# A four-layer transformer: a third score bank, one shared bank for all other products, and a later lead in the fourth layer

### Which function is being tuned?

```python
def _L3_attn_ref(x, Wq, bq, Wk, bk, Wv, bv, Wp, bp, bias_table, temperature):
    q = split_heads(x @ Wq + bq)
    k = split_heads(x @ Wk + bk)
    v = split_heads(x @ Wv + bv)
    energy = jnp.einsum('bhqd,bhkd->bhqk', q, k)
    rel = jnp.clip(pos[:, None] - pos[None, :] + (N - 1), 0, bias_table.shape[0] - 1)
    energy = energy + bias_table[rel].transpose(2, 0, 1)[None]
    att = jax.nn.softmax(energy / (scaling * temp), axis=-1)
    out = jnp.einsum('bhqk,bhkd->bhqd', att, v)
    return out.transpose(0, 2, 1, 3).reshape(B, N, C) @ Wp + bp

def _L3_ffn_ref(x, Wr, br, W1, b1, W2, b2):
    scores0 = x[:, 0, :] @ Wr + br
    _, idx = jax.lax.top_k(scores0, 2)
    h = jnp.einsum('bsd,bkde->bkse', x, W1[idx]) + b1[idx][:, :, None, :]
    h = jax.nn.gelu(h, approximate=False)
    o = jnp.einsum('bkse,bkef->bksf', h, W2[idx]) + b2[idx][:, :, None, :]
    return jnp.sum(o, axis=1) / 2

xn = _layernorm(x, axis=-1)
x = x + _L3_attn_ref(xn, ...) + _L3_ffn_ref(xn, ...)
```

### What does the change do?

The score ring of the fourth layer gets bank 0 as its third bank. The lead of every batch but the first, the router's product, and the turns of bank 1 share bank 1 (batch 0's lead, which runs within the third layer, keeps bank 0, and the first score waits until it is emptied). The second MLP product (h1) takes a turn in the score ring, as a guest after step 41. The lead of the next batch comes some ten score steps later in the list of steps. Which bank a name has now depends on the batch, so `fill`, `emptied` and `turns` take the batch too, in all layers, with no effect on the other three.

```diff
+        def turns(L, b, name):
+            return L.turn_first[name] if b.index == 0 and name in L.turn_first else L.turn[name]
...
+        def score_turn(L, n):
+
+            return n + sum(n > guest for guest in L.guests)
+
+        def score_bank(L, b, turn):
+            return L.ST[(b.index * L.st_full.per_batch + turn) % len(L.ST)]
...
             n = g * L.slots + i
-            st = L.ST[n % len(L.ST)]
-            pe.wait_ge(L.st_free.sem, L.st_free.at(b, n + 1 - len(L.ST)))
+            turn = score_turn(L, n)
+            st = score_bank(L, b, turn)
+            if b.index == 0 and n == 0 and L.turn_first:
+                ready(pe, L, b, "v")
+            pe.wait_ge(L.st_free.sem, L.st_free.at(b, turn + 1 - len(L.ST)))
...
-            L = attention_plan(3, False, ["xnT", "k", "q", "v", "merit", "h1"],
-                               ["pt0", "pt1", "h0", "pt2", "pt3", "mix", "aT", "out"],
-                               mx_banks, [bank[5], bank[6]], 8, None, True, copies=NHALF)
+            first = ["xnT", "k", "q", "v"]
+            L = attention_plan(3, False, [], first + ["merit", "pt0", "pt1", "h0", "pt2", "pt3", "mix", "aT", "out"],
+                               mx_banks, [bank[5], bank[6], bank[0]], 8, None, True, copies=NHALF, guests=(GELU_STEP,),
+                               first=first)
...
-                    (-66.0, "center", 0), (-63.0, "scale", 0), (-61.0, "norm", 0), (-60.3, "copy_norm", 0),
-                    (-59.0, "k", 0), (-58.2, "split_k", 0), (-56.4, "split_k_rest", 0),
-                    (-57.0, "q", 0), (-56.3, "split_q", 0), (-54.5, "v", 0), (-53.7, "add_v", 0),
-                    (-45.5 if n else -12.0, "choice", 0), (-44.7 if n else -11.2, "choose", 0),
-                    (40.2, "hidden", 0), (40.3, "hidden", 1), (GELU_STEP + 0.2, "gelu", 0), (GELU_STEP + 0.3, "gelu", 1),
+                    (-57.0, "center", 0), (-54.0, "scale", 0), (-50.6, "norm", 0), (-49.9, "copy_norm", 0),
+                    (-48.8, "k", 0), (-48.0, "split_k", 0), (-46.2, "split_k_rest", 0),
+                    (-47.1, "q", 0), (-46.4, "split_q", 0), (-45.0, "v", 0), (-44.2, "add_v", 0),
+                    (-43.4 if n else -12.0, "choice", 0), (-42.6 if n else -11.2, "choose", 0),
+                    (40.2, "hidden", 0), (GELU_STEP + 0.05, "hidden", 1), (GELU_STEP + 0.2, "gelu", 0), (GELU_STEP + 0.3, "gelu", 1),
...
                 def hidden(pe, L, b, k):
                     pe.wait_ge(L.picked.sem, L.picked.at(b, 16 * 4 * TOP3))
+                    if k == 1:
+                        turn = GELU_STEP + 1
+                        pe.wait_ge(L.st_free.sem, L.st_free.at(b, turn + 1 - len(L.ST)))
+                        pe.matmul(score_bank(L, b, turn)[:], L.w1[:, k, :], xnT[b.index % 3][:], start=True,
+                                  stop=True).then_inc(L.st_full.sem, 1)
+                        return
```

More of the change, by code:

```diff
@@ L246, in signal, with attention_plan @@
             return made_now
-        def attention_plan(n, causal, early, late, mx_banks, st_banks, p_ring, scale, biased=False, copies=1):
+        def attention_plan(n, causal, early, late, mx_banks, st_banks, p_ring, scale, biased=False, copies=1, guests=(),
+                           first=()):
             L = Layer()
@@ L290, in attention_plan @@
             L.kd = nc.dram_tensor(f"k_parts{n}", [NPART, HD, H, T], BF16, kind="Internal").ap()
-            common_signals(L, n, early, late + [f"mr{g}" for g in range(NG)])
+            L.guests = guests
+            common_signals(L, n, early, late + [f"mr{g}" for g in range(NG)], first)
             s = lambda name, k, before=0: signal(name, n, k, before)
@@ L309, in attention_plan, with common_signals @@
             return L
-        def common_signals(L, n, early, late):
+        def common_signals(L, n, early, late, first):
             s = lambda name, k, before=0: signal(name, n, k, before)
@@ L324, in common_signals, with fill, emptied @@
             L.turn = {name: t for t in rings for name in t.names}
-        def turns(L, name):
-            return L.turn[name]
+            L.turn_first = {name: L.early for name in first}
+        def turns(L, b, name):
+            return L.turn_first[name] if b.index == 0 and name in L.turn_first else L.turn[name]
         def take(pe, L, b, name):
-            t = turns(L, name)
+            t = turns(L, b, name)
             pe.wait_ge(t.done.sem, t.count(t.done, b, name, 0))
             return t.bank
-        def fill(L, name, ins):
-            ins.then_inc(turns(L, name).full.sem, 1)
+        def fill(L, b, name, ins):
+            ins.then_inc(turns(L, b, name).full.sem, 1)
         def there(eng, L, b, name):
-            t = turns(L, name)
+            t = turns(L, b, name)
             eng.wait_ge(t.full.sem, t.count(t.full, b, name, 1))
             return t.bank
-        def emptied(L, name, ins):
-            ins.then_inc(turns(L, name).done.sem, 1)
+        def emptied(L, b, name, ins):
+            ins.then_inc(turns(L, b, name).done.sem, 1)
         def ready(eng, L, b, name):
-            t = turns(L, name)
+            t = turns(L, b, name)
             eng.wait_ge(t.done.sem, t.count(t.done, b, name, 1))
@@ L418, in pe_norm @@
                 ins = pe.transpose(bk[:, t * P:(t + 1) * P], xn[b.parity][:, t, :], ident[:])
-            fill(L, "xnT", ins)
+            fill(L, b, "xnT", ins)
         def act_norm(act, L, b):
             bk = there(act, L, b, "xnT")
-            emptied(L, "xnT", act.copy(xnT[b.index % 3][:], bk[:]))
+            emptied(L, b, "xnT", act.copy(xnT[b.index % 3][:], bk[:]))
         def pe_project(pe, L, b, t):
@@ L446, in dve_split_k @@
             link(dve, L, dve.tensor_scalar(L.ks[:, 0, :], bk[:], L.bk[:, 0:1], None, ALU.add))
-            emptied(L, "k", dve.scalar_tensor_tensor(out=L.kr[:], in0=bk[:], scalar=L.bk[:, 0:1],
+            emptied(L, b, "k", dve.scalar_tensor_tensor(out=L.kr[:], in0=bk[:], scalar=L.bk[:, 0:1],
                                                      in1=L.ks[:, 0, :], op0=ALU.add, op1=ALU.subtract))
@@ L464, in act_split_q @@
             act.wait_ge(L.stored.sem, L.stored.at(b, 0))
-            emptied(L, "q", act.activation(L.qs[:, 0, :], bk[:], ACT.Identity, bias=L.bq[:, 0:1]))
+            emptied(L, b, "q", act.activation(L.qs[:, 0, :], bk[:], ACT.Identity, bias=L.bq[:, 0:1]))
         def pool_split_q(pool, L, b):
@@ L479, in dve_v @@
             bk = there(dve, L, b, "v")
-            emptied(L, "v", dve.tensor_tensor(
+            emptied(L, b, "v", dve.tensor_tensor(
                 copy_of(L.Vx, b)[:, :, :, 0:HD], bk[:].rearrange("p (t h d) -> p t h d", t=NT, d=HD),
@@ L594, in act_max_rows @@
             act.wait_ge(L.nmrow.sem, L.nmrow.at(b, 16 * max(g - 1, 0)))
-            emptied(L, f"mr{g}", act.copy(L.nmT[:, g % 2, :], view))
+            emptied(L, b, f"mr{g}", act.copy(L.nmT[:, g % 2, :], view))
+        def score_turn(L, n):
+            return n + sum(n > guest for guest in L.guests)
+        def score_bank(L, b, turn):
+            return L.ST[(b.index * L.st_full.per_batch + turn) % len(L.ST)]
         def pe_scores(pe, L, b, g, i):
@@ L674, in pe_turn_attention @@
                 ins = pe.transpose(bk[:, t * P:(t + 1) * P], L.att[:, t, :], ident[:])
-            fill(L, "aT", ins)
+            fill(L, b, "aT", ins)
         def act_turn_attention(act, L, b):
             bk = there(act, L, b, "aT")
-            emptied(L, "aT", act.copy(L.attT[:], bk[:]))
+            emptied(L, b, "aT", act.copy(L.attT[:], bk[:]))
         def pe_out(pe, L, b):
@@ L801, in lay_out @@
             L.max_turn = {key: n for n, key in enumerate(maxes)}
-            taken = [(b.index, name) for _, what, g, i, b in L.steps_in_time for name in filled(what, g, i)]
+            taken = [(b, name) for _, what, g, i, b in L.steps_in_time for name in filled(what, g, i) if name in L.turn]
             for ring in L.rings:
-                ring.order = {key: n for n, key in enumerate(key for key in taken if key[1] in ring.names)}
-                assert len(ring.order) == NBATCH * len(ring.names)
+                keys = [(b.index, name) for b, name in taken if turns(L, b, name) is ring]
+                ring.order = {key: n for n, key in enumerate(keys)}
+            assert sum(len(ring.order) for ring in L.rings) == NBATCH * len(L.turn)
         def filled(what, g, i):
@@ L1279, in finish @@
                                         start=True, stop=True)
-                    fill(L, "out", ins)
+                    fill(L, b, "out", ins)
                 L.own_pe = {"loaded": loaded, "keys": keys, "filled": filled, "logit": logit, "rank": rank, "out": finish}
@@ L1323, in gate @@
                     bk = there(dve, L, b, "logit")
-                    emptied(L, "logit", dve.tensor_tensor(
+                    emptied(L, b, "logit", dve.tensor_tensor(
                         L.lg[:], bk[:, 0:NT * E0].rearrange("p (t e) -> p t e", t=NT),
@@ L1378, in finish @@
```

(61 more changed lines are left out.)

61 lines of the change are left out of this document (31 added, 30 removed).

### Where does the old version spend its time?

The page is one execution under the profiler, slowest core; times in us unless marked ns, Lnnn a source line. Parts: engine busy times, 40 slices in busy tenths (PEclk is TensorE's granted clock), DMA queues, the critical chain, the costliest instruction groups (busy, mean ns, idle before and its releaser), DMA issues. The chain is left out here.

```text
span 2550.9 us, 45929 instructions
## 1 busy us (share of the span) xinstructions
PE 2208.6 (87%) x15619; PEld 1376.2 (54%) x15746; DVE 1564.6 (61%) x4339; ACT 1327.7 (52%) x2459; POOL 549.0 (22%) x575
## 2 busy tenths in 40 slices
PE   5899998999985899898985888888887988889986
PEld 3555554899973666667972444444443333333432
DVE  5788886111105788875335766677657777777763
ACT  4555556555544343341333555555544666666665
POOL 3434432000015466650002111111001100011100
PEclk9999999999997899999995999999998999999999
DMA  4222222677771101002652111111121111111111
GB/s 135 100 88 83 84 92 99 193 227 230 228 213 41 29 28 31 27 14 80 194 155 62 56 56 57 56 56 57 56 84 63 35 39 57 57 48 54 42 36 34
DMA packets 144279, 215.22 MB, mean 84 GB/s; under 512 B 23432, under 2 KB 96800, under 8 KB 144048
## 3 DMA queue, kind: packets, MB, share of 16 engines
q1 hardware_dynamic: 131840, 189.85, 24.1%
q0 software_dynamic: 10240, 20.99, 2.6%
q10 hardware_dynamic: 1968, 1.44, 0.2%
HBM read 159.62 MB, written 51.42 MB: 83 GB/s over the span
## 5 line engine op out<-in xcount | busy, mean ns | idle before, releaser
L556 DVE TENSOR_REDUCE arena<-bank 128x1 f32<-128x512 f32 (+4 forms) x1216 | 719.9, 615 | 341.5 <-PE bank L545 202.3
L630 ACT ACTIVATE arena<-bank 128x512 f32<-128x512 f32 x640 | 372.2, 598 | 324.7 <-PE bank L620 314.0
L539 PE MATMUL bank<-arena 125*128 125x512 bf16 (+3 forms) x1536 | 465.0, 341 | 41.5 <-DVE arena L556 16.8
L630 ACT ACTIVATE arena<-bank,inverse_scale 128x512 f32<-128x512 f32 x512 | 333.9, 687 | 178.0 <-PE bank L615 95.5
L609 PE MATMUL bank<-arena 128*128 128x512 bf16 (+3 forms) x1409 | 396.0, 326 | 24.9 <-DMA arena<-arena 13.4
L645 PE MATMUL bank<-arena 128*32 128x512 f32 (+3 forms) x3072 | 321.8, 502 | 0.9 <-ACT arena L630 0.8
L609 PEld LDWEIGHTS bank<-arena 128*128 128x128 bf16 x1536 | 139.4, 99 | 299.8 <-ACT arena L630 178.8
L962 POOL DMA_INDIRECT back_rows<-sorted_out,back_now x160 | 158.9, 993 | 501.6 <-issue 225.8
L539 PEld LDWEIGHTS bank<-arena 125*128 125x128 bf16 x1536 | 143.6, 100 | 197.0 <-DVE arena L556 94.1
L1245 ACT ACTIVATE arena<-bank,arena 128x256 f32<-128x256 f32 x320 | 131.9, 470 | 143.1 <-PE bank L1295 143.1
L1066 PE MATMUL bank<-arena 128*128 128x128 f32 x1664 | 202.5, 275 | 0.3 <-ACT arena L1245 0.3
(11 more groups left out here) (270 smaller groups left out, 3579.9 us busy)
## 6 DMA issues: line engine op xcount, KB each, us to landing
arena<-k_parts SPq DMA_DIRECT2D x96, 288.0 KB
arena<-q_parts SPq DMA_DIRECT2D x96, 288.0 KB
arena<-in_L_ffn_w SPq DMA_DIRECT2D x80, 320.0 KB, 3.6
arena<-in_L_ffn_w SPq DMA_DIRECT2D x80, 258.0 KB, 2.8
arena<-sorted_in SPq DMA_DIRECT2D x104, 128.0 KB, 2.8
sorted_out<-arena SPq DMA_DIRECT2D x104, 128.0 KB, 3.6
arena<-in_L_ffn_w SPq DMA_DIRECT2D x24, 512.0 KB, 3.9
k_parts<-arena SPq DMA_DIRECT2D x24, 384.0 KB
```

Of the source, the lines that this page charges most:

```text
L539: ins = pe.matmul(mx[:, k * w:(k + 1) * w], Qx[0:KMAX, h, q * P:(q + 1) * P], Kx[0:KMAX, h, 0:w], start=(k == 0 or not L.causal), stop=not ...
L556: ins = dve.reduce_max(L.mx[:, g % 2, q, heads[0]:heads[-1] + 1], mx[:, 0:w * len(heads) - far].rearrange("p (j k) -> p j k", k=w - far), ...
L630: act.activation(L.probs[:, n % L.PR, 0:w], st[:, 0:w], ACT.Exp, scale=L.scale).then_inc(L.st_free.sem, 1)
```

### What were the times without the change?

| | |
|---|---|
| time, median of 3 | 2556.48 us (2554.8 to 2559.46) |
| span of the profiled execution | 2550.9 us |
| TensorE busy | 2208.6 us (87%) |
| VectorE busy | 1564.6 us (61%) |
| ScalarE busy | 1327.7 us (52%) |
| exponentials of the fourth layer (L630, 512 of them) | 333.9 us, 687 ns each |
| first maxima of the fourth layer (L556, 512 of them) | 293.1 us, 586 ns on average |

### Did it help?

Change in run time: +0.89%.

The changed kernel took 2581.88 us (median of 4, 2568.1 to 2593.24) against 2555.96 us before; the ratio is 1.0089, with a 95% interval of 1.0058 to 1.012. Forecast were 2531 us.

What follows compares the result with a forecast made beforehand. It took TensorE to bound the fourth layer, busy 90.5 us of 100, so only its empty time and hidden waits could be won. 24 + 9 - 8 = 25 us off 2556.5 gave 2531 us, range 2508 to 2553.

Steps and rivals of the forecast that it cites:

- Ten steps are some 11 us, so the spreads will start behind that row transfer.: Fourth layer, later lead: spreads no longer delay the third row transfer; 9 us back of TensorE's 13.4 us wait.
- One shared bank charged at 8 us: Fourth layer, bank 1: an add or copy reached late by VectorE or ScalarE holds up the next product; 1 us a batch.
- The third score bank at 24 us: Fourth layer's scores: a fifth of the 119.8 us that score weight loads wait for exponentials is recoverable, 24 us in 510.
- The strongest way to the other side: Shared bank's turns, emptied by backlogged engines, cost TensorE 5 us a batch, eating both gains: 2572 us; slower given 0.10.

### Why was the prediction wrong?

It forecast 2531 us, from 2508 to 2553, and 0.82 for faster; the change took 2581.88 us, slower by 0.9%. The main cause is the later place of the lead, the products that prepare the next batch (xnT, k, q, v). Put alone into the kernel before, with every bank as it was, it took 2606.1 us against 2556.06, 50 us more. With the steps of the late lead placed wider apart and the spreads (the bulk DMAs that lay out the next batch's heads) held back behind the third row transfer (the small DMA that brings a group's max rows), all banks as changed, the kernel took 2528.13 us against 2550.95 beside it, 0.9% under the kernel before.

- **"Ten steps are some 11 us, so the spreads will start behind that row transfer."** This is the step that failed: the late lead was to free TensorE's wait for the third row transfer, a gain of 9 us. Before, counted from the load of expert weights that marks a batch, the spreads started at 10.9 us and the third row transfer at 17.2. After, they came at 20.8 and at 23.3. A step is the place of one score block in the order that every engine follows, and not a time: the lead's own products (xnT, k, q, v) and their waits now lay ahead of that row transfer and put it off by 6.1 us, while the spreads moved by 9.9. The prediction moved one and left the other standing. So the spreads were still 2.5 us ahead, TensorE's wait for the rows grew from 13.4 to 20.7 us instead of shrinking by 9, and holding the spreads back took 35.6 us off the changed kernel's time (0.0111 of the ratio, 28 us). As the kernel before paid 13.4 us of that wait too, the term was by this estimate a loss of some 15 to 22 us.
- **One shared bank charged at 8 us, with VectorE's backlog as the reason.** TensorE's waits for a late emptying did come (13.1 us for k, 6.6 for v, 4.1 for xnT, 6.3 more for the last divide, 30 us in all), but the prediction tied them to the shared bank. The late lead alone, each ring in its own bank, shows the same four numbers. With the lead late and two score banks, sharing itself costs 3.6 us (2596.35 against 2592.8), not told from none; with the lead at its old places it was not tried. What causes all but the wait for xnT is VectorE's fixed order: the centering, 1.2 us, was put ahead of the last divide, and q 0.9 steps behind the two operations that split k, which take 0.75 us each and start behind a maximum. The wait for xnT ends with a copy of ScalarE and stayed at 4.1 us when the steps were placed wider apart. That placing took 22.5 us off the changed kernel's time (0.0057 of the ratio, 14.5 us).
- **The third score bank at 24 us.** The mechanism was right and the size too large: taken away from the changed kernel alone, it costs 14.5 us (2596.35 against 2581.88). Waits of weight loads for exponentials fell by 37 us, so more than half of what was taken away did not reach the time. That it had lain under matmuls that still streamed, as the prediction says, fits this but is not shown.
- **The strongest way to the other side, 5 us a batch of turns held up, 2572 us.** Its price was about right (30 us over seven batches is 4.3), but it laid the waits to the one bank, where they stand with separate banks too; that its time came near the measured one is in part luck. A chance of 0.10 for slower was too low: the list of steps shows the centering and the divide changing places before any run.
- **The clock was left out.** The row wait and the last divide's wait are each followed by a stretch at 1.2 GHz in every second batch, which takes 82.1 to 82.4 us where its neighbours take 78.1 to 78.3. That is 4.1 us in three of the batches, some 12 us, where the kernel before has one such batch among its middle ones, 77.6 us against 75.2 to 75.7. With both edits there is none: six batches in a row take 72.8 to 73.1 us at full clock.

### What carries over to other kernels?

When work is moved in a fixed order of steps, redo the times of everything it passes: the moved work lengthens the steps between its old and its new place, and two transfers that looked ten steps apart can meet again. Check for each engine what the moved operations now stand in front of, and give the engine that empties a single-buffered turn its backlog plus its own duration (here some 2.5 us for k) before the next product. A small transfer that an engine waits for should be ordered ahead of bulk ones by a semaphore, not by hope of distance.

### What did the runs show of the hardware that was not expected?

The row transfer kept TensorE from its next score until 6.4 us after its issue when the spreads (288 KB each) ran beside it, and it was in within 2.25 us without them, although rows go out from ScalarE's queue and spreads from SyncE's. The Trainium skill, "DMA: Bandwidth & Descriptors", section "Issuing engines are not separate DMA queues", says that transfers from either interleave on the same 16 DMA engines; the traces agree, with those two times. Both kinds of transfer also write the same tile, and no run tells which of the two shared things slowed the rows.

The clock halved behind an idle stretch of TensorE of 2.83 us, and again behind one of 1.99 us, a wait for VectorE's divide. The timeline of the changed kernel from 2116 to 2121 us has the second:

```profile
2118.68 0.63 PE L688 MATMUL bank<-ident,arena 128*128 128x128 f32 x4 [1.99 <-DVE arena L680]
...
2119.59 0.40 PE L628 MATMUL bank<-arena,flipb 128*128 128x128 bf16 x2
```

and the eight attend matmuls that follow at 2120.45 take 1.93 us instead of 1.06. It did so in every second batch only, though the waits were there in all, and length alone does not tell them apart: behind a row wait of 3.10 us at 2315.32 the matmuls of 512 columns still took 0.39 us. The kernel before had such a fall once among its middle batches, behind its row wait of 2.94 us. The Trainium skill, "TensorE: Matmul & The Clock Gate", section "HAM oscillation — how this bites in real kernels", tells of a kernel in which waits for DMA throttle the clock over and over; the trace agrees as to the DMA wait, with 0.50 granted from 2072.4 to 2078.5, and adds that waits for VectorE of about 2 us were followed by it too.
